# Second biases of the experts in the down product, with activation functions and late polynomials in smaller portions

### What does this kernel compute?

```python
def _L0_cond_ref(x, adapter_mapping, W, b, lora_As, lora_Bs):   # B, T, C = 8, 128, 512
    base_out = jnp.einsum('bti,oi->bto', x, W) + b
    lora_out = jnp.einsum('btr,bro->bto', jnp.einsum('bti,bir->btr', x, lora_As[adapter_mapping]), lora_Bs[adapter_mapping])
    return base_out + lora_out * 2.0
...
def _L0_attn_ref(x, Wq, Wk, Wv, Wo, bo):    # 32 query heads, 8 groups, head size 128, rotary, causal softmax
...
    out = jnp.einsum('bgrts,bgsd->bgrtd', probs, v)
    return out @ Wo + bo
...
def _L0_cond2_ref(enc_x, coeffs):           # a polynomial of degree 7
    return jnp.polyval(coeffs[::-1], enc_x)
...
def _L0_ffn_ref(h, gate_w, gate_b, w1, b1, w2, b2):   # 3 experts, the best 2 of each batch by its first token
    ...
    pre = jnp.einsum('bsd,edf->ebsf', h, w1) + b1[:, None, None, :]
    act = jnp.stack([jnp.tanh(pre[0]), jax.nn.gelu(pre[1], approximate=False), jax.nn.silu(pre[2])])
    expert_out = jnp.einsum('ebsf,efd->ebsd', act, w2) + b2[:, None, None, :]
    ...
    for i in range(TOP_K):
        moe_out = moe_out + top_val[..., i:i + 1] * expert_out[top_idx[:, 0, i], batch_idx]
    return moe_out
...
x = x + _L0_attn_ref(_L0_cond_ref(x, ...), ...)
x = x + _L0_ffn_ref(_L0_cond2_ref(x, condB_coeffs), ...)
```

### What does the change do?

The second bias is no longer multiplied by its share and added on GpSimd. Each of the 16 down products begins with one more matmul: its stationary operand is a selector of six rows (`pick`, two rows for each expert, copied for the tile's expert into `picked` by ScalarE), its moving operand `b2_rows`, the high and the low part of the three biases, which VectorE makes in steps 60 and 61 (`split_b2`). The activation functions 0 to 5 are spread over steps 63, 64 and 65, the late ones stand in portions of one to four, the polynomials of batches 4 and 5 are spread over steps 64 to 66 and beyond, and `turn(0)` and `turn(1)` move ahead of `up(5)`. The order of the tail's first half is changed on all engines. Buffers for trash and selectors move, and some waits with them (declarations are left out below).

```diff
@@ -244,9 +245,11 @@
 
         arena = sb("arena", (place[0] - at_QT) // 4, at=at_QT)
         tile_at = [REP * C + i * C for i in range(SLOTS)]
-        trash_at = [(at_tables - at_QT) // 4, (at_trash - at_QT) // 4]
+        trash_at = [(at_a_f + 4 * C - at_QT) // 4, (at_trash - at_QT) // 4, 0]
         W1_apart = sb("W1_apart", KT * C, at=at_QT)
-        b2_bc = sb("b2_bc", NE * C, at=at_KT)
+        b2_rows = sb("b2_rows", C, F32R, at=at_KT + 8 * C)
+        pick = sb("pick", NE * P, F32R, at=at_tables)
+        picked = [sb("picked_0", P, F32R, at=at_tables + 4 * NE * P), sb("picked_1", P, F32R, at=at_trash + 4 * C)]
         b1_bc = sb("b1_bc", NE * C, at=at_prep)
         a_hl = [(sb(f"a_hi{i}", C, F32R, at=at_V + 16 * i * C // 2), sb(f"a_lo{i}", C, F32R, at=at_V + 16 * i * C // 2 + 4 * C))
                 for i in range(2)]
@@ -254,8 +257,7 @@
         pre += [a_f[:, 0:C], a_f[:, C:2 * C]] + [sb(f"pre{6 + i}", C, at=at_pT + 4 * (2 + i) * C) for i in range(2)]
         arena_h = sb("arena_h", KT * B * P, at=at_hT)
         spare = sb("spare", KT * B * P, at=at_hT + 4 * KT * B * P)
-        b2_sum = [spare[:, NE * B * P + HB * P:(NE + 1) * B * P], sb("b2_sum", C, at=at_QT)[:]]
-        spare_v = spare[:].rearrange("p (k b t) -> p k b t", k=KT, b=B)
+        b2_place = lambda t, k: t[0:2 * NE, k * B * P + HB * P:(k + 1) * B * P]
         late_prep = [sb(f"late_prep_{i}", C, at=at_KT + 4 * i * C) for i in range(2)]
         late_h2 = [sb(f"late_h2_{i}", C, at=at_pT + 4 * i * C) for i in range(2)]
         psum = ctx.enter_context(nc.psum_tensor("psum", [P, 8 * 512], F32))
@@ -487,14 +489,12 @@
                 load(i)
             sp.wait_ge(s_piece, len(PIECES))
             for e in range(NE):
-                sp.dma_start(spare_v[:, e, HB:], b2[e].rearrange("(b t) -> b t", t=P).partition_broadcast(P)).then_inc(s_b2_first, 16)
+                sp.dma_start(b2_place(spare, 0)[2 * e:2 * e + 2], b2[e].partition_broadcast(2)).then_inc(s_b2, 16)
             for i in range(UPS_READY, APART):
                 load(i)
             sp.wait_ge(s_S, ITEMS - 4)
             for i in range(APART, len(CHUNKS)):
                 sp.dma_start(raw_cols(i), source(*CHUNKS[i][1:])).then_inc(s_apart[i - APART], 16)
-            sp.wait_ge(s_poly, B - 1)
-            sp.dma_start(b2_bc[:], b2.rearrange("e c -> (e c)").partition_broadcast(P)).then_inc(s_b2, 16)
             for r in range(B):
                 sp.wait_ge(s_moe, TOP * (r + 1))
                 sp.dma_start(out[r], acc[:, r * C:(r + 1) * C]).then_inc(s_out, 16)
@@ -611,6 +611,8 @@
                     act.wait_ge(s_piece, NUMBER["H", r, 0] + 1)
                 else:
                     act.wait_ge(s_h2T, r - HB + 1)
+                if r == HB:
+                    act.wait_ge(s_applied, 2 * 6)
                 from_ = bank(NUMBER["H", r, 0] % RING if r < HB else H_BANKS[r % 2])
                 if r > 0:
                     act.wait_ge(s_abs, r)
@@ -627,6 +629,10 @@
 
             experts = {}
 
+
+            def trash_of(i):
+                return trash_at[1 if i % 2 else 0 if i < 2 * 6 else 2]
+
             def apply(i):
 
                 f, u = FUNCTIONS[i]
@@ -636,12 +642,14 @@
                 if i == 0:
                     act.wait_ge(s_S, ITEMS)
                     act.wait_ge(s_qk, len(ROPES))
+                if i == 2 * 6:
+                    act.wait_ge(s_lo, len(CHUNKS))
                 if u >= SLOTS:
                     act.wait_ge(s_aT, u - SLOTS + 1)
                 if i > 1:
                     act.wait_ge(s_applied, i - 1)
                 other = experts[u] - f
-                to = ((other * other + 3) >> 2).with_bounds(min_val=0, max_val=1) * (trash_at[i % 2] - tile_at[u % SLOTS]) + tile_at[u % SLOTS]
+                to = ((other * other + 3) >> 2).with_bounds(min_val=0, max_val=1) * (trash_of(i) - tile_at[u % SLOTS]) + tile_at[u % SLOTS]
                 act.activation(arena[:, bass.ds(to, C)], pre_of(u), (ACT.Tanh, ACT.Gelu, ACT.Silu)[f]).then_inc(s_applied, 1)
 
             def a_hi(u):
@@ -650,6 +658,9 @@
                     act.wait_ge(s_PV, ITEMS)
                 else:
                     act.wait_ge(s_down, u - 1)
+                if u == 0:
+                    act.wait_ge(s_b2_rows, 1)
+                act.copy(picked[u % 2][0:2 * NE], pick[0:2 * NE, bass.ds(experts[u] * P, P)].bitcast(F32))
                 act.copy(a_hl[u % 2][0][:], bank(TURN_BANKS[u % 2])).then_inc(s_a_hi, 1)
 
             for n in range(FIRST, LAST):
@@ -659,6 +670,9 @@
                     if n > 3:
                         act.wait_ge(s_Y, n - 3)
                     act.copy(oT_hi[:], bank(PV_BANK)).then_inc(s_oT_hi, 1)
+                if n == 65:
+                    apply(4)
+                    apply(5)
                 if live(n - 2):
 
                     act.wait_ge(s_PT, n - 1)
@@ -698,10 +712,13 @@
                     terms(r)
                 if n == LOGIT_STEP + 1:
                     route_exp(0)
+                if n == 63:
+                    apply(0)
+                    apply(1)
                 if n == 64:
                     terms(4)
-                    for i in range(0, 6):
-                        apply(i)
+                    apply(2)
+                    apply(3)
                 if n == 65:
                     terms(5)
                     apply(6)
@@ -710,25 +727,27 @@
                     terms(6)
                     for i in range(8, 12):
                         apply(i)
+            a_hi(0)
+            a_hi(1)
             for i in range(APART, len(CHUNKS)):
                 split_hi(i)
+            h2T_evacuate(4)
             terms(7)
-            a_hi(0)
-            a_hi(1)
-            h2T_evacuate(4)
             h2T_evacuate(5)
-            h2T_evacuate(6)
+            a_hi(2)
             for i in range(12, 16):
                 apply(i)
-            a_hi(2)
+            a_hi(3)
+            h2T_evacuate(6)
             apply(16)
             apply(17)
-            a_hi(3)
+            a_hi(4)
             h2T_evacuate(7)
-            a_hi(4)
-            for i in range(18, 24):
+            apply(18)
+            apply(19)
+            a_hi(5)
+            for i in range(20, 24):
                 apply(i)
-            a_hi(5)
             a_hi(6)
             route_exp(1)
             a_hi(7)
@@ -945,6 +962,8 @@
                     dve.wait_ge(s_piece, len(PIECES))
                 if u == 4:
                     dve.wait_ge(s_abs, HB)
+                if u == 5:
+                    dve.wait_ge(s_applied, 2 * 6)
                 if u == 6:
                     dve.wait_ge(s_Y, ITEMS)
                 if u >= 8:
@@ -961,11 +980,30 @@
                 r = u // TOP
                 row = acc[:, r * C:(r + 1) * C]
                 dve.wait_ge(s_down, u + 1)
-                dve.wait_ge(s_b2_sum, r + 1)
+                if u % (TOP * HB) == 0:
+                    dve.wait_ge(s_share, u // (TOP * HB) + 1)
                 if u > 0:
                     dve.wait_ge(s_moe, u)
                 dve.scalar_tensor_tensor(out=row, in0=bank(DOWN_BANKS[u % 2]), scalar=shares[:, u:u + 1], in1=row,
                                          op0=ALU.mult, op1=ALU.add).then_inc(s_moe, 1)
+
+
+            def split_b2(i):
+                hi, lo, whole = b2_place(hT_lo, 1), b2_place(hT_lo, 2), b2_place(spare, 0)
+                if i == 0:
+                    dve.wait_ge(s_b2, 16 * NE)
+                    dve.tensor_reduce(which_row[0:2 * NE], ident[0:2 * NE, 0:2 * NE].rearrange("p (e s) -> p s e", s=2),
+                                      AX_X, ALU.add)
+                    dve.wait_ge(s_qk, len(ROPES))
+                    for e in range(NE):
+                        one = [ident[0:2 * NE, 2 * e + s:2 * e + s + 1].to_broadcast([2 * NE, P]) for s in range(2)]
+                        dve.tensor_tensor(pick[0:2 * NE, e * P:(e + 1) * P], *one, ALU.add)
+                    link(dve.tensor_copy(hi, whole))
+                if i == 1:
+                    link(dve.tensor_tensor(lo, whole, hi.bitcast(F32), ALU.subtract))
+                    link(dve.tensor_scalar(whole, lo.bitcast(F32), which_row[0:2 * NE, 1:2], None, ALU.mult))
+                    dve.scalar_tensor_tensor(out=b2_rows[0:2 * NE], in0=hi.bitcast(F32), scalar=which_row[0:2 * NE, 0:1],
+                                             in1=whole, op0=ALU.mult, op1=ALU.add).then_inc(s_b2_rows, 1)
 
             def add_item(m):
                 dve.wait_ge(s_Y, m + 1)
@@ -981,6 +1019,8 @@
                 if live(n - 3):
                     dve.wait_ge(s_oT_hi, n - 2)
                     dve.tensor_tensor(oT_lo[:], bank(PV_BANK), oT_hi[:].bitcast(F32), ALU.subtract).then_inc(s_oT_lo, 1)
+                if n == 65:
+                    poly_third(4, 1)
                 if live(n - 2):
                     dve.wait_ge(s_pT_hi, n - 1)
                     dve.tensor_tensor(pT_lo[:], bank(PT_BANK), pT_hi[:].bitcast(F32), ALU.subtract).then_inc(s_pT_lo, 1)
```

(102 more changed lines are left out.)

### Where does the old version spend its time?

How to read it: one execution, slowest core, us unless ns; L and a number is a source line. 1 busy time by engine, 2 the same in 40 slices (tenths; PEclk the granted TensorE clock), 3 DMA queues, 4 the chain that set the end, 5 groups by cost and what they waited for, 6 DMA issues and landing times. The chain is left out here.

```text
span 744.1 us, 12009 instructions
## 1 busy us (share of the span) xinstructions
PE 715.4 (96%) x3733; PEld 602.9 (81%) x3733; DVE 389.5 (52%) x776; ACT 438.2 (59%) x1116; POOL 513.4 (69%) x489
## 2 busy tenths in 40 slices
PE   5999999999999999999999999999999998859998
PEld 4788888888888888888888888888878786747886
DVE  2643445444444444454444557766557644986333
ACT  4445655556666665665556647776576557546453
POOL 4568789758776987695568548875997778930630
PEclk9999999999999999999999999999999999989999
DMA  7624001102221322221001101121233231210001
GB/s 204 190 69 170 10 29 58 57 15 58 71 72 36 95 83 71 71 72 44 29 29 44 57 29 45 56 72 58 70 101 129 75 110 43 86 43 29 30 15 43
DMA packets 52943, 49.59 MB, mean 67 GB/s; under 512 B 4418, under 2 KB 39122, under 8 KB 52882
## 3 DMA queue, kind: packets, MB, share of 16 engines
q1 hardware_dynamic: 52162, 47.97, 21.4%
q10 hardware_dynamic: 432, 0.59, 0.2%
q0 software_dynamic: 288, 0.27, 0.1%
HBM read 46.72 MB, written 2.10 MB: 66 GB/s over the span
## 5 line engine op out<-in xcount | busy, mean ns | idle before, releaser
L1109 POOL TENSOR_TENSOR W_lo<-raw,W_hi 128x512 fp32r<-128x512 f32 x132 | 172.0, 1325 | 15.4 <-ACT W_hi L551 15.4
L686 ACT ACTIVATE probs<-probs,neg_max 128x64 f32<-128x64 f32 (+1 forms) x256 | 92.9, 364 | 118.0 <-DVE neg_max L1001 118.0
L1191 POOL TENSOR_TENSOR probs<-probs,row_inv 128x128 f32<-128x128 f32 (+1 forms) x128 | 62.3, 508 | 123.0 <-DVE row_inv L838 122.8
L1217 PE MATMUL psum<-hT_hi,W_hi 128*128 128x512 f32 x320 | 130.1, 407 | 0.0
L1219 PE MATMUL psum<-hT_hi,W_lo 128*128 128x512 f32 x320 | 125.2, 391 | 0.0
L1218 PE MATMUL psum<-hT_lo,W_hi 128*128 128x512 f32 x320 | 124.9, 390 | 0.0
L1139 POOL TENSOR_TENSOR rot_s<-rot_s,tables 128x512 f32<-128x512 f32 x80 | 103.6, 1295 | 8.5 <-ACT rot_s L580 5.6
L1217 PE MATMUL psum<-W_hi,oT_hi 128*128 128x512 f32 x256 | 101.6, 397 | 7.7 <-DVE oT_lo L983 5.8
L976 DVE TENSOR_TENSOR acc<-psum,acc 128x512 f32<-128x512 f32 x64 | 44.0, 688 | 116.1 <-PE psum L1219 116.1
L1218 PE MATMUL psum<-W_lo,oT_hi 128*128 128x512 f32 x256 | 100.5, 393 | 0.0
L1219 PE MATMUL psum<-W_hi,oT_lo 128*128 128x512 f32 x256 | 100.2, 391 | 0.0
(11 more groups left out here) (203 smaller groups left out, 1492.4 us busy)
## 6 DMA issues: line engine op xcount, KB each, us to landing
raw<-in_L_attn_Wq SPq DMA_DIRECT2D x48, 256.0 KB, 2.8
raw<-in_L_attn_Wo SPq DMA_DIRECT2D x48, 256.0 KB, 2.7
raw<-in_L_ffn_w SPq DMA_DIRECT2D x20, 256.0 KB, 2.8
raw<-in_L_attn_Wk SPq DMA_DIRECT2D x12, 256.0 KB, 2.7
raw<-in_L_attn_Wv SPq DMA_DIRECT2D x12, 256.0 KB, 2.7
acc<-in_x SPq DMA_DIRECT2D x4, 512.0 KB, 5.6
out<-acc SPq DMA_DIRECT2D x8, 256.0 KB, 2.0
b_bc<-in_L_ffn_b SPq DMA_DIRECT2D x2, 768.0 KB, 4.4
```

What stands on the lines that cost most here:

```text
L686: ins = act.activation(part, part, ACT.Exp, bias=neg_max[:, col:col + 1], accum_out=row_sum[:, col:col + 1])
L1109: pool.tensor_tensor(packed_view(lo, kind), split_view(raw_of(i), kind), packed_view(hi.bitcast(F32), kind), ALU.subtract).then_inc(s_lo, 1)
L1191: ins = pool.tensor_tensor(part, part, inv[:, :, th:th + 1].to_broadcast([P, 2, (th + 1) * H64]), ALU.mult)
L1217: pe.matmul(to, s_h, m_h, start=first and i == 0, stop=False)
```

### How long did it take before?

| | us |
|---|---|
| median of 3 runs (745.69 to 747.57) | 745.74 |
| the profiled execution | 745.77 |
| its span in the trace | 744.1 |
| TensorE busy | 715.4 (96%) |
| ScalarE busy | 438.2 (59%) |
| VectorE busy | 389.5 (52%) |
| GpSimd busy | 513.4 (69%) |
| granted clock, 630 to 640 us | 0.83 |
| granted clock, 660 to 670 us | 0.66 |
| granted clock in the other stretches of 10 us, 620 to 730 us | 1.00 |

### What was expected?

TensorE, busy 96% of the span, was taken as the bound. Gaps 10.5 us plus clock 1.7 us less 3.7 us for 16 matmuls gave 8.5 us gained: 737.2 us, between 732.8 and 742.8 us.

### Did it help?

Change in run time: +0.4%.

The changed kernel takes 748.79 us (median of 8 runs, 748.58 to 750.2), the kernel before 745.78 us beside it. The ratio is 1.004, with a 95% interval of 1.003 to 1.005: the change makes the kernel slower by 3.0 us, where 737.2 us was predicted. The profiled execution has a span of 746.9 us, 2.8 more than before.

What follows compares the result with a forecast made beforehand.

Steps and rivals of the forecast that it cites:

- TensorE bounds the kernel, and the change can gain only where it is idle, between 628 and 662 us: TensorE, busy 96% of the span, stands idle 13.5 us: 5.8 for oT_lo, 4.9 for hT_lo, 2.8 for a_f.
- Sixteen more matmuls at 0.23 us, 3.7 us: On TensorE: 16 more matmuls at the pitch of those in the tail cost 3.7 us, all on the path.
- The gaps and the low clock: 12.2 us of 16.9 would be won: TensorE, 628 to 662 us: 13.5 us of gaps, 3.4 us of low clock; 3 us and one fall stay.
- GpSimd's additions delay VectorE and the last split of the weights: GpSimd's additions delay its last W_lo, ending at 657.0 us; removal shortens polynomials and brings the first down product forward.
- Smaller portions of activation functions and polynomials let oT_hi and oT_lo through: ScalarE, between pT_hi and next oT_hi: six activation functions, 1.28 us table loads; two at a time let oT_hi through.
- The prediction's case against itself: Portions delay the last items' probabilities; gaps only move, 12.5 us idle and low clock stay: 748.4 us; 0.07 for slower.
- VectorE's operations take 1.67 us beside GpSimd and 0.74 us alone: VectorE, whole polynomial before the next oT_lo: operations take 1.67 us while GpSimd works, 0.74 us when it is idle.

### Why was the prediction wrong?

The kernel was forecast at 737.2 us and took 748.8, 3.0 more than before. The main cause of the loss is the price of the sixteen bias matmuls. Their stationary operand has six rows among neighbours of 128 rows, and each costs TensorE 0.59 us instead of the 0.23 us at which matmuls of 128 rows follow one another. With the same matmuls filled up with zeros to 128 rows, the kernel took 743.5 us instead of 748.8, and was faster than before (745.4); with the matmuls left out it took 741.4 us. But that price explains only 3.7 of the 11.6 us by which the forecast missed. The larger part, some 8 us, is the worth of the rest of the change, which was put at 12.2 us and measured as 4.0. So even with matmuls of full height the kernel would have missed the forecast, at 743.5 us.

- **TensorE bounds the kernel, and the change can gain only where it is idle, between 628 and 662 us.** Right. From the first product of the ninth tile (`up(8)`) to the end it had no room, 47.72 us busy before and 47.74 us in the changed kernel without its bias matmuls, and whatever was added there lengthened the end.
- **Sixteen more matmuls at 0.23 us, 3.7 us.** This term was mis-sized, and it alone turns the sign. In the last eight tiles TensorE's busy time rose by 0.59 us per matmul with six rows and by 0.24 with 128. On the end of the kernel the sixteen cost 748.8 - 741.4 = 7.4 us with six rows and 743.5 - 741.4 = 2.1 us with 128. The pitch of the neighbours was taken for an operand of another height (number of rows). The trace of the kernel before had a sign of it. The transposes of `gate_T`, with eight rows, start 0.32 us after the product of 128 rows ahead of them (553.27 after 552.95), the same distance as in front of the bias matmuls, with the same 0.35 us before the weight load. Further on they start 0.53 us after the transposes ahead of them; a product of 128 rows starts 0.35 us after such transposes (684.33 after 683.98):

```profile
552.95 0.39 PE L1219 MATMUL psum<-hT_hi,W_lo 128*128 128x512 f32 x1
553.27 0.32 PEld L1398 LDWEIGHTS psum<-ident,gate_T 8*128 8x128 f32 x4 [0.35 <-issue]
...
679.77 0.60 PE L1442 MATMUL psum<-ident,arena 128*128 128x128 f32 x4
680.30 0.41 PE L1398 MATMUL psum<-ident,gate_T 8*128 8x8 f32 x4
```

  The matmul with few rows and the one behind it both load their weights without the usual lead of one matmul. The Trainium skill says in "TensorEngine Tiling (Array Packing)", section "Key Properties", that changing the tiling mode, as distinct from the tile, drains TensorE. The traces agree as far as they go: two changes of height for each bias matmul cost 0.59 - 0.24 = 0.35 us together. That the chip counts six rows as another mode is an inference; for the bias matmul only 6 and 128 rows were run. The Trainium skill's "TensorE: Matmul & The Clock Gate", section "Why this matters for your kernels", gives a single matmul of 32 rows the time of one of 128. The traces agree for a matmul that stands alone, with six rows in place of 32: the first bias matmul, behind idle time, took 0.47 us with six rows and 0.47 us with 128:

```profile
651.77 0.47 PE L1478 MATMUL psum<-b_rows,picked 6*128 6x512 f32 x1 [3.24 <-issue]
```

```profile
651.25 0.47 PE L1479 MATMUL psum<-b_rows,picked 128*128 128x512 f32 x1 [3.23 <-issue]
```

  In the stream it is another matter, 0.59 against 0.24 us.
- **The gaps and the low clock: 12.2 us of 16.9 would be won**, 10.5 of 13.5 us of waits and 1.7 us for one fall of the clock. Also mis-sized, and the larger part of the miss: the changed kernel without its bias matmuls gained 4.0 us. The fall of the clock went, with one stretch of 10 us under full clock instead of two. But the waits were still 10.0 us there, and 8.5 in the changed kernel, where 3 were forecast. The step that failed is to count each gap of TensorE as an amount that can be taken away by itself. Behind a gap another chain can be nearly as long. With ScalarE's copies of the last weights moved ahead, the idle time of 3.24 us before the first down product went, but waits of 1.07 and 1.60 us for VectorE came in its place, and the waits in all fell only from 8.5 to 7.5 us. The time stayed the same (748.6 us), or fell by some 1.5 us if runs of equal granted clock are compared.
- **GpSimd's additions delay VectorE and the last split of the weights.** The first half is right, and it is the whole gain: the kernel before, with these additions alone left out, took 740.9 us, 4.5 us less. An operation of batch 5's polynomial took 0.75 us instead of 1.67 in it, and TensorE's waits of 2.8 us for a_f and 1.95 us for the last oT_lo went. The second half is not shown. The last W_lo ended 5.1 us earlier, at 651.9 instead of 657.0 us, but in the kernel before TensorE waited for hT_lo until 662.5 us, long after that split. Only in the new order did the first down product wait for the last W_lo, 3.24 us.
- **Smaller portions of activation functions and polynomials let oT_hi and oT_lo through.** The mechanism is there, the 3.4 us gap for oT_lo shrank to 1.3 at most. But the sum gained little. Without the second bias the old order took 740.9 us and the new one 741.4; with the bias matmuls of six rows the old order lost 4.2 us on the kernel before and the new one 3.0, and the intervals of the two overlap. The prediction's case against itself was that the portions delay the probabilities, leave 12.5 us of idle time and give 748.4 us. It hit the time by luck: pT_lo cost TensorE only 1.0 us and 8.5 us of idle time were left, while the bias matmuls cost twice what that case had put in.
- **VectorE's operations take 1.67 us beside GpSimd and 0.74 us alone.** Right as a price, but GpSimd's other work moved ahead when its additions went. In the new order the polynomial of batch 4 stands where GpSimd splits weights, and its operations are as slow as any before (1.55 to 1.79 us). VectorE's timeline of the changed kernel:

```profile
625.90 1.77 DVE L868 TENSOR_TENSOR late_prep<-late_prep,late_prep 128x512 f32<-128x512 f32 x1
...
628.91 1.71 DVE L870 SCALAR_TENSOR_TENSOR h<-h,coef,late_prep 128x512 f32<-128x512 f32 x1
630.54 1.79 DVE L871 SCALAR_TENSOR_TENSOR late_prep<-late_prep,coef,late_prep 128x512 f32<-128x512 f32 x1
632.36 0.69 DVE L1026 TENSOR_TENSOR pT_lo<-psum,pT_hi 128x512 fp32r<-128x512 f32 x1
```

  The two operations put ahead of pT_lo take 3.4 us together, and TensorE waits 1.0 us for it. The operation that reads PSUM and SBUF (0.69) is not stretched. The Trainium skill's "GPSIMD Engine Reference", section "Key points", has GpSimd share its SBUF interfaces with VectorE and names VectorE instructions with two SBUF inputs as those that meet contention; the trace agrees, 1.7 against 0.7 us.

In one sum: 745.4 us before, 4.0 us less by the rest of the change (741.4), 2.1 us more for sixteen matmuls of full height (743.5), and 5.3 us more because they have six rows (748.8). The last of these times was measured beside 745.8 us for the kernel before and the others beside 745.4, so some 0.4 us of the last step may come from that.

### What carries over to other kernels?

A small matmul put into a full stream of TensorE is not to be priced by its neighbours when its stationary operand has another height than theirs: at 512 columns six rows cost 0.59 us where 128 rows cost 0.24, so zeros that filled it up to 128 rows were the cheaper choice here. Before work is moved from an engine with slack to the one that bounds the kernel, look in the trace for one instruction of the very shape that will be added, and measure from the start of the one before to the start of the one after. When several gaps stand in a row, ask of each what ends next behind it; one run that only leaves out the suspected work says more than the sum of the gaps.

### What did the runs show of the hardware that was not expected?

- Between matmuls of 128 rows, one with six rows and 512 columns lengthens the stream by 0.59 us and one with 128 rows by 0.24, at a granted clock of 1.00 and 0.99. Its duration in the trace is not what tells them apart: it is 0.50 us against 0.39 in the stream, but 0.47 us for both behind idle time, and 0.50 us for the matmul of 128 rows that follows the one of six.
- The weight load that usually starts one matmul ahead starts together with its matmul when the number of rows changes, on the way to six rows and on the way back (705.83 and 706.26 us). Behind four transposes of 128 rows it comes late too, without a change of height (load at 684.30, matmul at 684.33 us, in the kernel before), so a late load alone does not prove one.
- ScalarE's copy of a selector of six partitions and 128 columns takes 0.30 us, and so does one of 128 partitions and 128 columns, where a copy of 128 partitions and 512 columns takes 0.57: the number of partitions made no difference here.
- An execution can lose clock in a part that no edit touches: with the same kernel the mean granted clock was 0.995, 0.998 or 1.000, and the time 748.6 to 749.3, 747.3, or 745.5 to 745.9 us.
